# A graph layer with residual and layer norm on eight cores: x^T piece by piece, no warm-up products, x's scale signalled early, two jobs moved to ScalarE

## The chip, the cores and the metric

The kernel runs on all 8 cores of one Trainium2 chip, each core with one of the eight batches; the cores exchange nothing. Each core has TensorE (PE: products; PEld: its weight loads), VectorE (DVE), ScalarE (ACT), GpSimd (POOL) and SyncE (SP: DMA issue). The metric is the device time of the slowest core in microseconds, the median of several executions. Before the change it is 197.12 us.

## The reference

Per batch, x is 1024 x 512. Two projections of x give two kernels over all pairs of rows, both causal and without the diagonal (here "causal" is a 0/1 adjacency matrix, about 0.4% ones plus the diagonal):

```python
z_l = x @ W_lang.T;  z_g = x @ W_grav.T;  v = x @ W_V.T
zn  = z_l / max(norm(z_l), EPS)
A_l = max(zn @ zn.T, 0) * not_eye
A_g = exp(-d2(z_g) / (2 sigma^2)) * not_eye       # d2: squared distances of rows
K   = w * rows_to_one(A_l * adj) + (1 - w) * rows_to_one(A_g * adj)
y   = layernorm(x + (K @ v) @ W_O.T, eps=1e-5)
```

## The kernel before

It is written engine by engine with hand-placed semaphores, so the order of each engine's work is the order of its code, and an instruction that waits holds up all that stand behind it on its engine. Most products are made in three float16 passes (a high and a low part of each operand).

**Setup.** x^T (`xT32`, two halves of 512 columns by four chunks of 128 rows) comes in six pieces on ACT's DMA queue, W_lang^T in four pieces on SP's. In HBM x^T is laid out as half, partition, chunk, column, so in a one-chunk piece each partition's 2 KB run stands 8 KB from the next. TensorE first does 12 transposes of the identity (`WARM_UP`), then `left_first_half` (L537): 16 float32 products of raw x by raw W_lang, behind each pair of pieces. Between them stand two transposes (`spread_top`, L581) that spread the maxima of W_lang and of x to all partitions. From x's maximum VectorE makes the power-of-two scale `sx` (L786 to L788) and then the factor `fraw` (L864) that undoes the missing scales; one signal, `scale_ready`, is given by `fraw` and releases ScalarE's `split_x` (L641, high halves of x) and `z_hi` (L652, which uses `fraw`), then VectorE's `split_x` (L846) and `z_lo` (L838), then TensorE's `left_second_half` (L558). Its fourth column of products needs a bank that the first `z_lo` frees. After that come the other projections, the product of W_V and W_O, the Gram matrices' diagonal blocks, and the projections `vo` (L406).

**Rows.** The loop over eight blocks of 128 rows (i = 0 to 7) makes both Gram rows on TensorE (L444), column sums (`degrees`, L482), spreads of row coefficients (`spread_coef`, L493), and three blocks late the output row (`out_row`, L513). VectorE has, per row: `mask_l` (L984, L987), `coefficients` (L1000 to L1004), from row 4 the residual of an output row (`residual`: L1049 and the layer norm's moments by L1052 and L1055), `distances` (L966), `form_k` (L1010), `mask_g` (L973, L975), `add_low` (L1037), `row_lo` (L1020), `scale_low` (L1029). ScalarE has the exponentials (L700), `scale_exponent` (L706, after the coefficients), `row_hi` (L728), `copy_coef` (L714), `low_column` (L735) and `normalise` (L741). GpSimd has, per row: `masked_norms` (L1162), `low_l_norms` (L1169: the low left tiles, a row of the lower triangle kept transposed, times 1/norm), `accumulate` for both kernels (L1182), `scale_low` (L1190), `split_low` (L1197) and `layer_norm` (L1203 to L1212). An output row's bank is freed for the row after next when its residual has been taken (`out_drained`).

**End.** The last output row is made in two halves of columns; its moments come from VectorE, its power from GpSimd, its normalisation and two stores from VectorE and SP.

Of the kernel before, what the change touches and what calls it, by code (L numbers as in the profile page):

```python
# [41 lines left out]
DMA = 16  # L42
WARM_UP = 12
HI, LO = 0, 1
# [4 lines left out]
def program(nc, x, xT, adj, WlT, Wg_blocks, Wv, WoT, gate_logit, log_sigma, y):  # L49
# [70 lines left out]
    with ExitStack() as ctx:  # L120
# [3 lines left out]
        def signal(name):  # L124
            return ctx.enter_context(nc.semaphore(name))
# [57 lines left out]
        coef = sb("coef", [P, NT, 2])  # L183
        stats = sb("stats", [P, NT, 2, 6])
        mv = sb("mv", [P, NT, 2])
        lnp = sb("lnp", [P, NT, 3])
# [18 lines left out]

        x_hi = [signal(f"x_half{h}_hi") for h in range(HALVES)]
        w_hi = signal("w_hi")
# [3 lines left out]
        e_scaled = signal("e_scaled")  # L211
        coef_b_ready = signal("coef_b_ready")
        k_hi_ready = signal("k_hi_ready")
        low_hi = signal("low_hi")
        y_ready = signal("y_ready")

# [30 lines left out]
        rmask_ready = signal("rmask_ready")  # L247
        low_l_ready = signal("low_l_ready")
        acc_ready = [signal("acc_l_ready"), signal("acc_g_ready")]
# [135 lines left out]
        def _(pe):  # L385
# [82 lines left out]
            def degrees(i):  # L468

                if i == 0:  # L470

                    pe.wait_ge(low_l_ready, 1)
# [111 lines left out]
            pe.wait_ge(ident_ready, 1)  # L584
            for n in range(WARM_UP):
                nc.tensor.transpose(row_ps[0][:, n % (BANK // P) * P:(n % (BANK // P) + 1) * P], ident[:], ident[:])

            left_first_half()
# [44 lines left out]
        @block.scalar  # L633
        def _(act):
            for n, (h, c0, c1) in enumerate(x_pieces):
                nc.scalar.dma_start(xT32[:, h, c0:c1, :], xT[h, :, c0:c1, :]).then_inc(x_loaded[n], DMA)

# [58 lines left out]
            def exponent(i):  # L696
# [33 lines left out]
            def low_column(i):  # L730
# [18 lines left out]
            v_hi(2)  # L749
            exponent(0)  # L750
            for i in range(NT):
                if i < LAST:
                    scale_exponent(i)
# [14 lines left out]
                for r in normalise_in_row[i]:  # L768
                    normalise(r)
            low_column(LAST)  # L770
            for r in rest(normalise_in_row)[:-1]:
                normalise(r)

        @block.vector
        def _(dve):
# [247 lines left out]
            def scale_low(i):  # L1023

                dve.wait_ge(low_l_ready, i + 1)
                dve.wait_ge(coef_b_ready, i + 1)
# [13 lines left out]
            def residual(i):  # L1040
# [6 lines left out]
                for n, (src, cols) in enumerate(parts):  # L1047
                    dve.wait_ge(out_ready, i + n + 1)
                    nc.vector.scalar_tensor_tensor(rows[:, i, cols], src, bc[:, 4:5], rows[:, i, cols],  # L1049
                                                   ALU.mult, ALU.add).then_inc(out_drained, 1)  # L1050
                    dve.wait_ge(out_drained, i + n + 1)
                    last = nc.vector.bn_stats(stats[:, i, n, :], rows[:, i, cols])  # L1052
                link(last)
                moments = stats[:, i, 0:len(parts), :].rearrange("p n s -> p (n s)")
                nc.vector.bn_aggr(mv[:, i, :], moments).then_inc(mv_ready, 1)  # L1055

# [53 lines left out]
            for cols in halves_of_d:  # L1110
                nc.vector.tensor_scalar(rows[:, LAST, cols], rows[:, LAST, cols], mv[:, LAST, 0:1], lnp[:, LAST, 1:2],
                                        ALU.subtract, ALU.mult).then_inc(y_half_ready, 1)

        @block.gpsimd
        def _(pool):
# [48 lines left out]

            def low_l_norms(i):

                pool.wait_ge(gram_drained[L], i + 2)
                row = low_row(L, i)
                nc.gpsimd.tensor_scalar(row, row, rn[:, i:i + 1], 1.0, ALU.mult, ALU.mult).then_inc(low_l_ready, 1)  # L1169

            def accumulate(i, k):

                pool.wait_ge((low_l_ready, low_g_ready)[k], i + 2)
                if i == 0:
# [25 lines left out]
            def layer_norm(i):  # L1200

                pool.wait_ge(mv_ready, i + 1)
                nc.gpsimd.tensor_scalar(lnp[:, i, 0:1], mv[:, i, 1:2], LN_EPS, 1.0, ALU.add,  # L1203
                                        ALU.mult).then_inc(pool_link, 1)
                pool.wait_ge(pool_link, 2 * i + 1)
# [3 lines left out]
                else:  # L1209
                    power.then_inc(pool_link, 1)  # L1210
                    pool.wait_ge(pool_link, 2 * i + 2)
                    nc.gpsimd.tensor_scalar(lnp[:, i, 2:3], mv[:, i, 0:1], lnp[:, i, 1:2], -1.0, ALU.mult,  # L1212
                                            ALU.mult).then_inc(ln_ready, 1)
# [9 lines left out]
            for t, run in low_diagonal(L):  # L1223
                last = nc.gpsimd.tensor_tensor(run, run, rn[:, t].unsqueeze(2).broadcast_to([P, HALF, P]), ALU.mult)
            last.then_inc(low_l_ready, 1)

# [3 lines left out]
            for i in range(NT):  # L1230
                if i + 1 < LAST:
                    masked_norms(i + 1)
                if i < LAST:
                    low_l_norms(i)
                    accumulate(i, L)
# [54 lines left out]
```

## Time and profile before

| | us |
|---|---|
| times of three runs | 197.55, 196.13, 197.12 |
| median | 197.12 |
| the profiled execution's own time | 196.61 |
| its span, slowest core (core 2) | 194.9 |
| outside the span | 1.7 |
| spans of the other cores | 192.7 to 194.3 |
| DVE, ACT, POOL busy on core 2 | 148.1, 60.8, 97.2 |

A span runs from a core's first to its last instruction. "Busy" counts an instruction from start to end, waits for a memory port included. In a timeline each row has its start, its duration, engine, line, operation and operands; "[0.52 <-issue]" behind a row is the engine's idle time ahead of it and what ended it. In the list of waits the three numbers are the total, the count and the longest.

### The profile page before, as it was taken

The page shows a single profiled execution, that of the slowest core. Times are in us where ns is not written, and L with a number is a line of the kernel's source. Part 1 is how long each engine was busy: PE and PEld are TensorE (multiplying, and loading weights), DVE is VectorE, ACT ScalarE, POOL GpSimd, SP SyncE. Part 2 cuts the span into 40 slices and gives each one's busy share as a digit, 9 for nine tenths or more (in the row PEclk, how much of TensorE's full clock was granted, in tenths as well). Part 3 has the DMA queues.
Part 4 walks back from the last instruction along what each step waited for, and adds up shares of the span by engine and source line. Part 5 has one row for each costly group of instructions (what it writes and reads, how often), then busy time and mean ns, then how long its engine had stood idle before and what let it go on. Part 6 is the DMA issues. An engine that isn't in the chain of part 4 may idle for free.

```text
span 194.9 us, 2800 instructions; the slowest of 8 cores (192.7 to 194.9 us)
## 1 busy us (share of the span) xinstructions
PE 179.5 (92%) x1050; PEld 98.0 (50%) x1050; DVE 148.1 (76%) x267; ACT 60.8 (31%) x100; POOL 97.2 (50%) x115
## 2 busy tenths in 40 slices
PE   5399969999999999999999999999999997998990
PEld 4144414443444479844665564545464653543570
DVE  0370789789793236999798989989999999969343
ACT  0200572781572214023205315151413133443310
POOL 1000795093000000035199958788685988898721
PEclk9999999999999999999999999999999999999999
DMA  6989989900000000000000221119911202011231
GB/s 83 275 291 227 229 348 370 309 25 0 2 0 3 0 0 3 0 3 2 0 0 3 47 47 37 25 22 167 330 29 27 44 13 67 14 54 59 76 140 54
DMA packets 13469, 16.69 MB, mean 86 GB/s; under 512 B 8336, under 2 KB 8592, under 8 KB 13328
## 3 DMA queue, kind: packets, MB, share of 16 engines
q1 hardware_dynamic: 11552, 12.32, 23.3%
q10 hardware_dynamic: 1904, 4.19, 7.1%
q8 instruction: 8, 0.13, 0.3%
q14 instruction: 5, 0.04, 0.1%
HBM read 12.58 MB, written 2.10 MB: 75 GB/s over the span
## 4 chain that ended last, share of the span: by engine, by line
PE 53%; DVE 30%; issue 6%; ACT 5%; DMA 4%; POOLq 0%; DVEq 0%; POOL 0%
PE banks L406 17%; PE banks L444 15%; PE banks L513 12%; PE banks L537 6%; DMA xT<-xT 4%; DVE wpart L791 3%; DVE k_row L1020 2%; DVE low_l L1029 2%; DVE xs L846 2%; ACT xs L641 1%; DVE zl L838 1%; DVE sq L926 1%; DVE xpart L791 1%; DVE wvo L830 1%; ACT wg L646 1%
## 5 line engine op out<-in xcount | busy, mean ns | idle before, releaser
L444 PE MATMUL banks<-zg 128*128 128x128 f16 (+3 forms) x216 | 25.0, 272 | 0.0
L444 PE MATMUL banks<-zl 128*128 128x128 f16 (+3 forms) x216 | 24.9, 272 | 0.0
L513 PE MATMUL banks<-vo,wg 128*128 128x512 f16 (+1 forms) x120 | 21.6, 336 | 0.7 <-issue 0.7
L513 PE MATMUL banks<-vo,wl 128*128 128x512 f16 x96 | 21.7, 379 | 0.5 <-DVE vo L936 0.5
L406 PE MATMUL banks<-wvo,xs 128*128 128x512 f16 x96 | 22.0, 379 | 0.1
L406 PE MATMUL banks<-xs,wg 128*128 128x512 f16 x96 | 21.0, 379 | 0.0
L1219 POOL TENSOR_TENSOR norm<-sq,half 128x8 f32<-128x8 f32 x1 | 1.7, 1667 | 38.6 <-DVE sq L926 38.6
L537 PE MATMUL banks<-xT,low_l 128*128 128x512 f32 x32 | 17.3, 698 | 3.4 <-DMA xT<-xT 3.4
L444 PEld LDWEIGHTS banks<-zl 128*128 128x128 f16 x216 | 16.3, 98 | 8.1
L444 PEld LDWEIGHTS banks<-zg 128*128 128x128 f16 x216 | 16.4, 100 | 7.2
L513 PEld LDWEIGHTS banks<-vo,wg 128*128 128x128 f16 x120 | 11.6, 98 | 9.2 <-issue 1.1
L1162 POOL TENSOR_TENSOR rmask<-mask,rn_b 128x896 f32<-128x896 f32 (+6 forms) x7 | 9.6, 1378 | 11.9 <-DVE low_l L987 7.2
L406 PEld LDWEIGHTS banks<-xs,wg 128*128 128x128 f16 x96 | 9.4, 98 | 11.1
L513 PEld LDWEIGHTS banks<-vo,wl 128*128 128x128 f16 x96 | 9.3, 99 | 10.8 <-DVE vo L936 0.9
L406 PEld LDWEIGHTS banks<-wvo,xs 128*128 128x128 f16 x96 | 9.3, 98 | 10.6 <-DVE vo L936 0.6
L706 ACT ACTIVATE e_row<-e_row,coef 128x896 f32<-128x896 f32 (+6 forms) x7 | 5.1, 723 | 30.3 <-DVE coef L1004 30.3
L791 DVE TENSOR_REDUCE wpart<-low_l 128x1 f32<-128x512 f32 (+1 forms) x8 | 7.5, 946 | 8.2 <-DMA low_l<-WlT 8.2
L537 PEld LDWEIGHTS banks<-xT,low_l 128*128 128x128 f32 x32 | 7.0, 227 | 12.3 <-issue 8.4
L558 PE MATMUL banks<-xs,wl 128*128 128x512 f16 x48 | 10.8, 379 | 1.9 <-ACT xs L641 1.3
L1130 POOL TENSOR_SCALAR low_g_late<-low_l,wscale 128x512 f32<-128x512 f32 x4 | 2.7, 698 | 19.3 <-DVE wscale L788 19.3
L1190 POOL TENSOR_TENSOR xT<-xT,coef_b 128x512 f32<-128x512 f32 (+3 forms) x8 | 11.0, 1378 | 0.8 <-ACT coef_b L714 0.8
L1037 DVE TENSOR_TENSOR low_l<-low_l,xT 128x512 f32<-128x512 f32 (+3 forms) x8 | 9.5, 1187 | 1.4 <-POOL low_g_late L1190 1.4
(146 smaller groups left out, 320.7 us busy)
## 6 DMA issues: line engine op xcount, KB each, us to landing
mask<-adj SPq DMA_DIRECT2D x1, 4096.0 KB, 23.0
xs<-x ACTq DMA_DIRECT2D x1, 2048.0 KB, 10.3
y<-xs SPq DMA_DIRECT2D x7, 256.0 KB, 2.1
low_l<-WlT SPq DMA_DIRECT2D x4, 256.0 KB, 8.5
xT<-xT ACTq DMA_DIRECT2D x4, 256.0 KB, 8.9
xT<-xT ACTq DMA_DIRECT2D x2, 512.0 KB, 10.3
low_l<-Wg_blocks SPq DMA_DIRECT2D x2, 512.0 KB, 4.4
low_l<-Wv SPq DMA_DIRECT2D x2, 512.0 KB, 9.8
```

The costliest lines, as they stand in the source:

```text
L406: last = nc.tensor.matmul(out, left(a, c), right(b, c), start=(n == 0), stop=(n == len(passes) - 1))
L444: last = nc.tensor.matmul(gram[k][:, place], z[k][:, l, c, tokens], z[k][:, r, c, others], start=(c == 0 and n == 0), stop=(c == DC - 1 an ...
L513: last = nc.tensor.matmul(out, left[:, a, j, :], vo[:, b, j, cols], start=(n == 0), stop=(n == len(passes) - 1))
L537: last = nc.tensor.matmul(setup_bank(c), w32[WL][:, d, c * P:(c + 1) * P], xT32[:, 0, d, :], start=(d == 0), stop=(d == DC - 1))
L558: last = nc.tensor.matmul(setup_bank(RAW + c), wl[:, a, d, c * P:(c + 1) * P], xs[:, b, d, halves[1]], start=(d == 0 and n == 0), stop=(d ...
L706: nc.scalar.activation(part, part, ACT.Identity, scale=coef[:, i, G:G + 1]).then_inc(e_scaled, 1)
L791: return nc.vector.tensor_reduce(out, in_, AX_X, ALU.max, apply_absolute_value=True)
L846: nc.vector.scalar_tensor_tensor(xs[:, LO, c, halves[1]], xT32[:, 1, c, :], sx[:], xs[:, HI, c, halves[1]], ALU.mult, ALU.subtract).then_i ...
L1020: nc.vector.tensor_tensor(k_row[:, LO, part], a_row[:, i % 2, part], k_row[:, HI, part], ALU.subtract).then_inc(k_lo_ready, 1)
L1037: last = nc.vector.tensor_tensor(run, run, other, ALU.add)
L1162: nc.gpsimd.tensor_tensor(rmask[:, row], mask_up(i).rearrange("p t q -> p (t q)"), rn_b[:, (i + 1) * P:], ALU.mult).then_inc(rmask_ready, 1)
L1190: last = nc.gpsimd.tensor_tensor(run, run, factor, ALU.mult)
```

## The change

x^T is laid out in HBM so that each of the six pieces is one contiguous block. The 12 transposes of the identity go. `scale_ready` of x is given by `sx` itself, and `fraw` is made by ScalarE behind its first `split_x`, with a wait for its own result. `low_l_norms` moves from GpSimd to ScalarE, ahead of `scale_exponent`. For rows 0 to 6 VectorE's residual also gives the row's sum (`accum_out`), ScalarE makes the negative mean and the sum of squared differences (`variance`), and GpSimd takes the variance from there; VectorE's L1052 and L1055 stay for the last row alone.

```diff
-            for n in range(WARM_UP):
-                nc.tensor.transpose(row_ps[0][...], ident[:], ident[:])
...
             for n, (h, c0, c1) in enumerate(x_pieces):
-                nc.scalar.dma_start(xT32[:, h, c0:c1, :], xT[h, :, c0:c1, :]).then_inc(x_loaded[n], DMA)
+                start = (h * DC + c0) * P * BANK
+                piece = xT[start:start + (c1 - c0) * P * BANK].rearrange("(p c n) -> p c n", p=P, c=c1 - c0)
+                nc.scalar.dma_start(xT32[:, h, c0:c1, :], piece).then_inc(x_loaded[n], DMA)
...
                 if n < RAW:
                     split_x(1, n)
+                if n == 0:
+                    nc.scalar.activation(fraw[:], sx[:], ACT.Identity, scale=wscale[:, WL:WL + 1]).then_inc(fraw_ready, 1)
+                    act.wait_ge(fraw_ready, 1)
...
+            def low_l_norms(i):
+                act.wait_ge(gram_drained[L], i + 2)
+                row = low_row(L, i)
+                nc.scalar.activation(row, row, ACT.Identity, scale=rn[:, i:i + 1]).then_inc(low_l_ready, 1)
+            def variance(i):
+                act.wait_ge(out_drained, i + 1)
+                nc.scalar.activation(nmean[:, i:i + 1], row_sum[:, i:i + 1], ACT.Identity, scale=-1.0 / D).then_inc(nmean_ready, 1)
+                act.wait_ge(nmean_ready, i + 1)
+                nc.scalar.activation(squares_of[:], rows[:, i, :], ACT.Square, bias=nmean[:, i:i + 1],
+                                     accum_out=square_sum[:, i:i + 1]).then_inc(variance_ready, 1)
...
-            link(scale_from(sx[:], xtop[:], xtmp[:]))
-            nc.vector.tensor_tensor(fraw[:], wscale[:, WL:WL + 1], sx[:], ALU.mult).then_inc(scale_ready, 1)
+            scale_from(sx[:], xtop[:], xtmp[:]).then_inc(scale_ready, 1)
...
+                    if i < LAST:
+                        nc.vector.scalar_tensor_tensor(rows[:, i, cols], src, bc[:, 4:5], rows[:, i, cols], ALU.mult,
+                                                       ALU.add, accum_out=row_sum[:, i:i + 1]).then_inc(out_drained, 1)
+                        continue
...
-                nc.gpsimd.tensor_scalar(row, row, rn[:, i:i + 1], 1.0, ALU.mult, ALU.mult).then_inc(low_l_ready, 1)
...
+                    pool.wait_ge(variance_ready, i + 1)
+                    first = nc.gpsimd.tensor_scalar(lnp[:, i, 0:1], square_sum[:, i:i + 1], 1.0 / D, LN_EPS, ALU.mult, ALU.add)
```

On ScalarE, at x's scale, before: `xs` is the high half of x, `zl` the projection.

```order
L641 ACTIVATE xs<-xT,sx 128x512 [waits scale_ready]
L652 ACTIVATE zl<-banks,fraw 128x512 [waits proj_ready]
L641 ACTIVATE xs<-xT,sx 128x512
L652 ACTIVATE zl<-banks,fraw 128x512 [waits proj_ready]
L641 ACTIVATE xs<-xT,sx 128x512
```

And now:

```order
L648 ACTIVATE xs<-xT,sx 128x512 [waits scale_ready]
L672 ACTIVATE fraw<-sx,wscale 128x1
L659 ACTIVATE zl<-banks,fraw 128x512 [waits proj_ready,fraw_ready]
L648 ACTIVATE xs<-xT,sx 128x512
L659 ACTIVATE zl<-banks,fraw 128x512 [waits proj_ready]
```

The row that makes `fraw` has come in between the first two, with a wait for it behind it.

On GpSimd, in row 2 of the loop (`rmask` is the masked norms, `acc_l` and `acc_g` the running sums of the low tiles), before:

```order
L1162 TENSOR_TENSOR rmask<-mask,rn_b 128x512 [waits gram_l_drained]
L1169 TENSOR_SCALAR low_l<-low_l,rn 128x640 [waits gram_l_drained]
L1182 TENSOR_TENSOR acc_l<-acc_l,low_l 128x640 [waits acc_l_ready,low_l_ready]
L1182 TENSOR_TENSOR acc_g<-acc_g,xT 128x512 [waits acc_g_ready,low_g_ready]
L1190 TENSOR_TENSOR xT<-xT,coef_b 128x3x128 [waits coef_b_ready]
```

And now:

```order
L1199 TENSOR_TENSOR rmask<-mask,rn_b 128x512 [waits gram_l_drained]
L1216 TENSOR_TENSOR acc_l<-acc_l,low_l 128x640 [waits acc_l_ready,low_l_ready]
L1216 TENSOR_TENSOR acc_g<-acc_g,xT 128x512 [waits acc_g_ready,low_g_ready]
L1224 TENSOR_TENSOR xT<-xT,coef_b 128x3x128 [waits coef_b_ready]
L1231 TENSOR_TENSOR wl<-low_l,wl 128x256 [waits low_hi]
```

The scaling of the low tiles has gone from GpSimd; on ScalarE it now stands ahead of `scale_exponent`.

On VectorE, in row 4 (from the coefficients to the first masked row), before:

```order
L1004 TENSOR_TENSOR coef<-banks,fixed 128x2 [waits vec_link]
L1049 SCALAR_TENSOR_TENSOR xs<-banks,bc,xs 128x512 [waits out_ready,rows_loaded]
L1052 BN_STATS stats<-xs 128x6 [waits out_drained]
L1055 BN_AGGR mv<-stats 128x2 [waits vec_link]
L966 SCALAR_TENSOR_TENSOR e_row<-banks,nsq,nsq_b 128x256 [waits gram_g_ready]
L1010 SCALAR_TENSOR_TENSOR a_row<-a_row,coef,e_row 128x384 [waits e_scaled]
L973 SCALAR_TENSOR_TENSOR low_g_late<-e_row,mask 128x256 [waits exp_done]
```

And now:

```order
L1034 TENSOR_TENSOR coef<-banks,fixed 128x2 [waits vec_link]
L1083 SCALAR_TENSOR_TENSOR xs,row_sum<-banks,bc,xs 128x512 [waits out_ready,rows_loaded]
L996 SCALAR_TENSOR_TENSOR e_row<-banks,nsq,nsq_b 128x256 [waits gram_g_ready]
L1040 SCALAR_TENSOR_TENSOR a_row<-a_row,coef,e_row 128x384 [waits e_scaled]
L1003 SCALAR_TENSOR_TENSOR low_g_late<-e_row,mask 128x256 [waits exp_done]
```

The two rows of moments have gone, and the residual has a second output.

## Rows read from the trace of the kernel before

**Rows 1.** The page: its first line, and busy time, share and instructions.

```profile
span 194.9 us, 2800 instructions; the slowest of 8 cores (192.7 to 194.9 us)
...
PE 179.5 (92%) x1050; PEld 98.0 (50%) x1050; DVE 148.1 (76%) x267; ACT 60.8 (31%) x100; POOL 97.2 (50%) x115
```

**Rows 2.** Waits of PE, core 2: who for whom, total us, times, longest.

```profile
PE banks L537 <- DMA xT<-xT: 3.4, 1, 3.4
...
PE banks L493 <- DVE coef L1004: 1.4, 1, 1.4
...
PE banks L513 <- issue: 0.7, 1, 0.7
...
PE banks L513 <- DVE vo L936: 0.5, 1, 0.5
```

**Rows 3.** Timeline, core 2, the first products: start, us, engine, line, names, idle ahead.

```profile
7.15 0.69 DVE L791 TENSOR_REDUCE wpart<-low_l 128x1 f32<-128x512 f32 x1 [7.15 <-DMA low_l<-WlT]
...
7.80 0.50 PEld L537 LDWEIGHTS banks<-xT,low_l 128*128 128x128 f32 x2 [3.81 <-DMA low_l<-WlT]
...
13.94 0.20 PEld L537 LDWEIGHTS banks<-xT,low_l 128*128 128x128 f32 x1 [0.52 <-issue]
14.38 0.19 PEld L537 LDWEIGHTS banks<-xT,low_l 128*128 128x128 f32 x1 [0.24 <-issue]
```

**Rows 4.** Timeline, core 1, the same stretch.

```profile
7.42 0.69 DVE L791 TENSOR_REDUCE xpart<-xT 128x1 f32<-128x512 f32 x1 [1.35 <-DMA xT<-xT]
...
8.04 0.30 PEld L537 LDWEIGHTS banks<-xT,low_l 128*128 128x128 f32 x1 [0.24 <-issue]
...
8.86 0.34 PEld L537 LDWEIGHTS banks<-xT,low_l 128*128 128x128 f32 x1 [0.52 <-issue]
```

**Rows 5.** Windows, core 4: stretch, length, five engines' busy, granted clock, DMA share, GB/s.

```profile
8.00:10.00 2.00, 1.84 (x3) 0.84 (x4) 0.69 (x1) 0.00 (x0) 0.00 (x0) 0.56 1.02 378
```

**Rows 6.** Timeline, core 2, from x's scale to TensorE's second start; last, a one-column row.

```profile
24.40 0.16 DVE L788 RECIPROCAL sx<-xtmp 128x1 f32<-128x1 f32 x1
24.59 1.16 DVE L864 TENSOR_TENSOR fraw<-wscale,sx 128x1 f32<-128x1 f32 x1
25.79 0.72 ACT L641 ACTIVATE xs<-xT,sx 128x512 f16<-128x512 f32 x1 [2.49 <-DVE fraw L864]
26.41 0.67 ACT L652 ACTIVATE zl<-banks,fraw 128x512 f16<-128x512 f32 x1
...
27.32 0.74 DVE L838 SCALAR_TENSOR_TENSOR zl<-banks,fraw,zl 128x512 f16<-128x512 f32 x1
...
28.11 5.57 PE L558 MATMUL banks<-xs,wl 128*128 128x512 f16 x25 [0.66 <-DVE zl L838]
...
42.05 0.23 ACT L682 ACTIVATE gtmp<-gate 128x1 f32<-128x1 f32 x1
```

**Rows 7.** Timeline, core 2, row 2 of the loop: ScalarE, GpSimd and VectorE.

```profile
128.30 0.83 ACT L706 ACTIVATE e_row<-e_row,coef 128x640 f32<-128x640 f32 x1 [4.48 <-DVE coef L1004]
...
128.68 0.80 POOL L1169 TENSOR_SCALAR low_l<-low_l,rn 128x640 f32<-128x640 f32 x1
...
129.56 2.02 POOL L1182 TENSOR_TENSOR acc_l<-acc_l,low_l 128x640 f32<-128x640 f32 x1
...
130.19 1.95 DVE L973 SCALAR_TENSOR_TENSOR xT<-e_row,mask 128x512 f32<-128x512 f32 x1
...
132.06 0.68 DVE L975 SCALAR_TENSOR_TENSOR e_row<-e_row,mask 128x512 f32<-128x512 f32 x1
```

**Rows 8.** Timeline, core 2, VectorE: an accumulator's read, row 4's moments, a late residual.

```profile
142.35 0.08 DVE L975 DVE_READ_ACCUMULATOR e_row<-e_row,mask 128x1 f32 x1
...
148.52 0.69 DVE L1052 BATCH_NORM_STATS2 stats<-xs 128x6 f32<-128x512 f32 x1
...
149.25 0.18 DVE L1055 BATCH_NORM_AGGREGATE mv<-stats 128x2 f32<-128x6 f32 x1
...
178.22 0.74 DVE L1049 SCALAR_TENSOR_TENSOR xs<-banks,bc,xs 128x512 f32<-128x512 f32 x1
```

More of the change, by code:

```diff
@@ L42 @@
 DMA = 16
-WARM_UP = 12
 HI, LO = 0, 1
@@ L183, in program @@
         coef = sb("coef", [P, NT, 2])
-        stats = sb("stats", [P, NT, 2, 6])
-        mv = sb("mv", [P, NT, 2])
+        stats = sb("stats", [P, 2, 6])
+        mv = sb("mv", [P, 2])
+        row_sum = sb("row_sum", [P, LAST])
+        nmean = sb("nmean", [P, LAST])
+        squares_of = sb("squares_of", [P, D], F16)
+        square_sum = sb("square_sum", [P, LAST])
         lnp = sb("lnp", [P, NT, 3])
@@ L214, in program @@
         low_hi = signal("low_hi")
+        nmean_ready = signal("nmean_ready")
+        variance_ready = signal("variance_ready")
         y_ready = signal("y_ready")
@@ L769, in _ @@
                     normalise(r)
+                for r in residual_in_row[i]:
+                    variance(r)
             low_column(LAST)
             for r in rest(normalise_in_row)[:-1]:
+                if r + 1 < LAST:
+                    variance(r + 1)
                 normalise(r)
@@ L1023, in scale_low @@
             def scale_low(i):
-                dve.wait_ge(low_l_ready, i + 1)
+                if i == 0:
+                    dve.wait_ge(low_l_diag_ready, 1)
+                else:
+                    dve.wait_ge(low_l_ready, i)
                 dve.wait_ge(coef_b_ready, i + 1)
@@ L1051, in residual @@
                     dve.wait_ge(out_drained, i + n + 1)
[L1052 to L1055, printed above, removed]
+                    last = nc.vector.bn_stats(stats[:, n, :], rows[:, i, cols])
+                if i == LAST:
+                    link(last)
+                    nc.vector.bn_aggr(mv[:], stats[:].rearrange("p n s -> p (n s)")).then_inc(mv_ready, 1)
             dve.wait_ge(mask_ready, 1)
@@ L1110, in _ @@
             for cols in halves_of_d:
-                nc.vector.tensor_scalar(rows[:, LAST, cols], rows[:, LAST, cols], mv[:, LAST, 0:1], lnp[:, LAST, 1:2],
+                nc.vector.tensor_scalar(rows[:, LAST, cols], rows[:, LAST, cols], mv[:, 0:1], lnp[:, LAST, 1:2],
                                         ALU.subtract, ALU.mult).then_inc(y_half_ready, 1)
@@ L1163, in masked_norms @@
                                         ALU.mult).then_inc(rmask_ready, 1)
-            def low_l_norms(i):
-                pool.wait_ge(gram_drained[L], i + 2)
-                row = low_row(L, i)
-                nc.gpsimd.tensor_scalar(row, row, rn[:, i:i + 1], 1.0, ALU.mult, ALU.mult).then_inc(low_l_ready, 1)
             def accumulate(i, k):
-                pool.wait_ge((low_l_ready, low_g_ready)[k], i + 2)
+                if k == L:
+                    pool.wait_ge(low_l_ready, i + 1)
+                else:
+                    pool.wait_ge(low_g_ready, i + 2)
                 if i == 0:
@@ L1200, in layer_norm @@
             def layer_norm(i):
-                pool.wait_ge(mv_ready, i + 1)
-                nc.gpsimd.tensor_scalar(lnp[:, i, 0:1], mv[:, i, 1:2], LN_EPS, 1.0, ALU.add,
-                                        ALU.mult).then_inc(pool_link, 1)
+                if i < LAST:
+                    pool.wait_ge(variance_ready, i + 1)
+                    first = nc.gpsimd.tensor_scalar(lnp[:, i, 0:1], square_sum[:, i:i + 1], 1.0 / D, LN_EPS, ALU.mult, ALU.add)
+                else:
+                    pool.wait_ge(mv_ready, 1)
+                    first = nc.gpsimd.tensor_scalar(lnp[:, i, 0:1], mv[:, 1:2], LN_EPS, 1.0, ALU.add, ALU.mult)
+                first.then_inc(pool_link, 1)
                 pool.wait_ge(pool_link, 2 * i + 1)
@@ L1224, in _ @@
                 last = nc.gpsimd.tensor_tensor(run, run, rn[:, t].unsqueeze(2).broadcast_to([P, HALF, P]), ALU.mult)
-            last.then_inc(low_l_ready, 1)
+            last.then_inc(low_l_diag_ready, 1)
             pool.wait_ge(spread_read, 2 * HALVES)
@@ L1259, in blocks, with x_by_pieces @@
         return np.ascontiguousarray(np.asarray(w).reshape(D // P, P, D // P, P).transpose(0, 3, 2, 1))
+    def x_by_pieces(rows):
+        blocks_of_x = rows.reshape(N // BANK, BANK, D // P, P).transpose(0, 3, 2, 1)
+        pieces = [blocks_of_x[0][:, c:c + 1] for c in range(D // P)]
+        pieces += [blocks_of_x[1][:, c:c + 2] for c in range(0, D // P, 2)]
+        return np.ascontiguousarray(np.concatenate([piece.reshape(-1) for piece in pieces]))
     NT = N // P
@@ L1279 @@
         "x": np.ascontiguousarray(x[core]),
-        "xT": np.ascontiguousarray(x[core].reshape(N // BANK, BANK, D // P, P).transpose(0, 3, 2, 1)),
+        "xT": x_by_pieces(x[core]),
         **shared,
```

13 lines of the change are left out of this document (8 added, 5 removed).

## The prediction

> **What bounds the kernel now.** I read the page first. TensorE is busy 92% of a span of 194.9 us, VectorE 76%, and the eight cores' spans lie between 192.7 and 194.9 [rows 1]. So the time is TensorE's chain plus what TensorE waits for, and the second view is its list of waits [rows 2]. Four waits are left that this change can reach: 3.4 us for the first piece of x^T, 1.4 us at L493 for VectorE's `coef` of row 6, 0.5 us ahead of the first output row for VectorE's last `vo`, and 0.7 us at L513 near the end. Between these TensorE runs without a pause, so a microsecond won by another engine counts only up to the next of these waits; a microsecond won by TensorE before the rows shifts all that follows, as the other engines take their pace from it.
>
> The third view is the timeline of the start. On core 2, the slowest, VectorE has W_lang's first piece at 7.15 us, and TensorE loads its first product at 7.80, when x's piece has come [rows 3]. Each float32 product is two loads. At 13.94 the idle time ahead of a load is still 0.52, at 14.38 it is 0.24: there the spacing is 0.44 us, half of the 0.82 that core 1's rows show while slow [rows 4]. So core 2 spent 6.1 us at half pace, which cost it half of that, 3.1 us. Core 4's window from 8 to 10 us has a mean granted clock of 0.56, near the lower of the two levels (1.2 of 2.4 GHz) [rows 5]. Core 1 is the other kind: its load at 8.04 had full spacing, the next one, 0.82 us later, had not [rows 4]; there the warm-up's clock was still up at the first product and then fell. All that comes later takes nearly the same time on every core, so what separates the spans is when the first product starts and how long it runs at the lower level.
>
> The fourth view is the timeline at x's scale [rows 6], the fifth that of the rows [rows 7, 8].
>
> **The change part by part.**
>
> *x's scale signalled ahead of its product.* `sx` is ready at 24.40 + 0.16 = 24.56. The product `fraw` has one column, as `sx` has, but took 1.16 us, 1.0 longer than `sx`, beside GpSimd's split of W_lang. ScalarE's first `split_x` started at 25.79, 0.04 after it, and `z_hi` 0.62 after that [rows 6]. Now `split_x` starts at 24.60, `fraw` on ScalarE at 25.22 and ends at 25.45 (0.23, from the one-column ScalarE row). With 0.1 for the wait on its own result, an estimate from the gaps between these rows, `z_hi` runs from 25.55 to 26.22 (0.67), `z_lo` from 26.27 to 27.01 (0.74), and TensorE's second start, which stood behind `z_lo` at 28.11, comes at about 27.06: 1.05 earlier. VectorE's own `split_x` lies ahead of `z_lo` and may be held by GpSimd as `fraw` was, up to 1.0, of which about 0.15 is slack. Bounds: 1.17 (all of `fraw`) and 0.2. I take **0.9**, as the one `split_x` of before beside the same GpSimd work shows little of such a hold: from `z_lo`'s start at 27.32 it can be read that it was done 0.71 after its release.
>
> *x^T piece by piece.* The same bytes in the same runs of 2 and 4 KB; what changes is the distance of the runs in HBM, 8 KB before and 2 KB now for the one-chunk pieces. W_lang's pieces are contiguous already and have the same size and start, so they are the nearest row: on core 2 x came 0.65 after W (7.15 against 7.80), on core 1 VectorE stood idle 1.35 behind a reduction of 0.69, so x came 2.0 after W [rows 3, 4]. If the distance is the cause, x comes when W does; if the queue or the sharing of the DMA engines is, nothing changes. Bounds 0 and 1.3 (midway between the two lags; on core 2 itself 0.65). I take **0.6**. All of it counts, because TensorE has nothing to do before.
>
> *No warm-up.* On core 2 the first product ran at half pace in spite of it, so there it removes nothing. On core 1 about 0.8 us of full pace goes (from 8.04 to 8.86 and what lay ahead of it), worth 0.4; but every core other than core 2 has at least 0.6 in hand (194.9 against 194.3). I take **0**. Its bounds are those of luck with the clock: had core 2 risen as early as its neighbours, the next slowest core would bound, 0.6 below; and a core that loses the 0.4 may become the slowest.
>
> *Low left tiles on ScalarE.* GpSimd loses one instruction per row (0.80 in row 2), and ScalarE gets it ahead of `scale_exponent`. ScalarE stood idle 4.48 us there waiting for `coef` [rows 7], and the new instruction is released by the end of `mask_l`, one set of coefficients ahead; its width is that of L706, so 0.83 in row 2, against about 0.95 of coefficients. Its cover is this idle time; without it `form_k` would be late by at most the 0.83. What it gives: L973 took 1.95 in row 2 where the same width (L975) takes 0.68, because it came at 130.19 while GpSimd's `acc_l` ran from 129.56 to 131.58 [rows 7]. `acc_l` now starts 0.88 earlier. Not all of that reaches VectorE, since `form_k`, just ahead of L973, may now stand behind it: between nothing and 0.8 per row, I take 0.4 each in rows 2 and 3 (0.8) and nothing in rows 4 and 5, where the residual lies between.
>
> The Trainium skill ("SBUF — State Buffer", section "Who interferes with whom") says that a VectorE instruction with two SBUF inputs and a GpSimd instruction that reads SBUF shut each other out for the whole instruction, and that the order of issue decides who waits. The 1.95 against 0.68 agrees. By that rule alone the hold is moved from L973 to `form_k` and the 0.8 would be 0; it speaks for the second rival below.
>
> *Moments on ScalarE.* VectorE's rows 4 to 7 lose L1052 and L1055: 148.52 to 149.43, 0.91 per row, less a read of the accumulator, 0.08 [rows 8]: 0.83. ScalarE gets 0.23 + 0.72 (the rows of one column and of 512) at the end of each row, where it waits for the next `coef`; a read of its accumulator is in no row, between 0 and 0.23. GpSimd's `layer_norm` waits for this instead of L1055, behind its `split_low`, which covers it. For the last row nothing changes.
>
> *The sum on TensorE's waits.* Up to its last `vo` VectorE gains 0.4 of row 2: of the 0.5 wait, 0.4 goes. Up to `coef` of row 6 VectorE gains 0.8 + 2 x 0.83 = 2.5 and needs 0.5 + 1.4 = 1.9 to keep ahead of TensorE: the 1.4 goes, and the rest of the 0.5 may stay. Together **1.8** (bounds 0, if the holds only move and grow, and 1.9, since TensorE cannot gain more than it waits). The 0.7 at the end ends when the residual of row 4 has been taken: 178.22 + 0.74 = 178.96 [rows 8]. That residual stands behind `add_low(7)`, which waits for GpSimd; VectorE gains another 1.66 in rows 6 and 7, TensorE comes 1.8 earlier. I take half, **0.3** (0 to 0.7).
>
> Sum: 0.9 + 0.6 + 0 + 1.8 + 0.3 = 3.6. Against the profiled execution's own 196.61 (span 194.9 and 1.7 around it) that is 193.0; against the median of the three runs, 0.5 higher, 193.5. I predict **193.1**.
>
> **The rivals.**
>
> *x lands as before.* The rest stands: 193.1 + 0.6 = 193.7. For it: on core 2 W itself came at 7.15, so both were slow to start. Chance 0.22.
>
> *The holds move.* If GpSimd's earlier `acc_l` holds `form_k` for 0.4 more per row in rows 2 to 5 than L973 gains, VectorE's 1.66 from two rows of moments is spent (4 x 0.4 = 1.6) and the waits of 0.5, 1.4 and 0.7 stay; then only the setup counts, 1.5: 195.1 to 195.2. It decides from 0.4 per row on. For it: GpSimd is as near behind VectorE in row 2 as the rows show. Against: GpSimd has 0.8 less to do per row in all. Chance 0.17.
>
> *More from the start.* x comes 1.3 earlier and all cores leave the lower level as early as the faster ones: another 0.7 + 0.6, 191.8. Chance 0.12.
>
> *The clock, on the other side.* Without the warm-up TensorE stays at the lower level through all 28 loads ahead of x's spread instead of the 7 of core 2 (6.1 / 0.82): 21 x (0.82 - 0.44) = 8.0 more, 201.1. It takes back the whole gain from about 9 more slow loads on (3.6 / 0.38), that is if the lower level lasts 13 us or longer after the first product. Against it: core 2's products alone brought its clock up after 6.1 us, when nothing of its warm-up was left. Chance 0.04.
>
> The Trainium skill ("TensorE: Matmul & The Clock Gate", part "The HAM clock gate") says that the array is throttled by default and sustained activity releases it. By that rule the removed transposes are activity that no longer counts; core 1's first loads agree, core 2's do not show any use of it.
>
> **How the numbers follow.** The forecast has 0.45 (own range 192.3 to 193.9), the rivals 0.22, 0.17, 0.12 and 0.04. About 1% is what a measurement of this kernel can tell from no change: faster means below 195.15. The forecast, the first and the third rival lie below it, and a third of the second: 0.83 with a little taken off for what I have not seen, 0.81. Within 1%: the rest of the second rival and small clock losses, 0.15. Slower: 0.04. From 191.5 to 195.2 the range takes in all but the outer parts of the third and second rival and the fourth.
>
> **What would show it.** `split_x` should start 0.04 after `sx`, and TensorE's second start about 2.8 after the start of the reciprocal that makes it (now 3.7). x's first reduction should follow W's at once on most cores. The spacing of the first products should halve about 6 us after the first at the latest, as on core 2. L973 should be near 0.7 in row 2 and `form_k` below 1.2. TensorE's waits at L493 and for `vo` should be gone. I am wrong if ScalarE's `scale_exponent` comes more than 0.3 after `coef`, if `form_k` takes 1.5 or more in several rows, if GpSimd waits for the variance ahead of `layer_norm`, or if a core stays at the lower level beyond 10 us.

## The result, and the profile after

Four runs of the changed kernel took 191.44 us in the median (190.50 to 191.52), against 197.3 for the kernel before. The ratio is 0.970, with an interval of 0.965 to 0.975. So the change gains 5.9 us, 2.3 more than the sum of the prediction's terms (3.6), and the time lies just below the range that the prediction gave (191.5 to 195.2).

The page of the changed kernel, its first line and the busy times, answers to [rows 1]. The second fence is TensorE's complete list of waits on core 5, the slowest (who for whom, total us, times, longest), and answers to [rows 2].

```profile
span 188.8 us, 2792 instructions; the slowest of 8 cores (185.8 to 188.8 us)
...
PE 175.5 (93%) x1038; PEld 95.5 (51%) x1038; DVE 139.1 (74%) x259; ACT 71.9 (38%) x129; POOL 89.3 (47%) x108
```

```profile
PE banks L544 <- DMA xT<-xT: 6.2, 1, 6.2
PE banks L565 <- DVE zl L869: 0.8, 1, 0.8
PE banks L588 <- DVE wmax L826: 0.5, 1, 0.5
```

On this core the waits at L493, for `vo` and at L513 are gone (core 0 alone keeps 0.3 for `coef`). The wait for x^T is longer in the list because there are no transposes ahead of it: TensorE stands from 0 to 6.2, where before its first product began at 7.80 on the slowest core. VectorE gave up 9.0 us, GpSimd 7.9, and ScalarE took 11.1.

The timeline of the start on core 5 (start, us, engine, line, names, idle ahead) answers to [rows 3]:

```profile
4.95 0.69 DVE L822 TENSOR_REDUCE wpart<-low_l 128x1 f32<-128x512 f32 x1 [4.95 <-DMA low_l<-WlT]
6.13 0.69 DVE L822 TENSOR_REDUCE xpart<-xT 128x1 f32<-128x512 f32 x1 [0.49 <-DMA xT<-xT]
6.21 0.50 PEld L544 LDWEIGHTS banks<-xT,low_l 128*128 128x128 f32 x2 [6.21 <-issue]
...
9.79 0.34 PEld L544 LDWEIGHTS banks<-xT,low_l 128*128 128x128 f32 x1 [0.52 <-issue]
...
10.55 0.19 PEld L544 LDWEIGHTS banks<-xT,low_l 128*128 128x128 f32 x1 [0.43 <-issue]
...
10.98 0.19 PEld L544 LDWEIGHTS banks<-xT,low_l 128*128 128x128 f32 x1 [0.24 <-issue]
```

Here is the first surprise: not only x comes earlier, W_lang does too (4.95, against 7.15 in [rows 3]), although nothing was done to it. The half pace, read from the spacing of the loads, ends 4.3 us after the first load (10.55). The granted clock on record doesn't show it: from 5 to 10 us it reads 1.00 on all eight cores of the changed kernel, also where the loads stand 0.85 apart.

The timeline at x's scale answers to [rows 6]:

```profile
21.86 0.16 DVE L819 RECIPROCAL sx<-xtmp 128x1 f32<-128x1 f32 x1
22.06 0.72 ACT L648 ACTIVATE xs<-xT,sx 128x512 f16<-128x512 f32 x1 [1.29 <-DVE sx L819]
22.68 0.28 ACT L672 ACTIVATE fraw<-sx,wscale 128x1 f32<-128x1 f32 x1
22.88 0.86 DVE L877 SCALAR_TENSOR_TENSOR xs<-xT,sx,xs 128x512 f16<-128x512 f32 x1 [0.86 <-ACT xs L648]
...
23.72 0.75 DVE L869 SCALAR_TENSOR_TENSOR zl<-banks,fraw,zl 128x512 f16<-128x512 f32 x1
...
24.52 0.82 PE L565 MATMUL banks<-xs,wl 128*128 128x512 f16 x3 [0.79 <-DVE zl L869]
```

TensorE's second start comes 2.66 after the start of `sx`'s reciprocal; it was 3.71. Row 2 of the loop answers to [rows 7]:

```profile
124.00 0.83 ACT L716 ACTIVATE low_l<-low_l,rn 128x640 f32<-128x640 f32 x1 [4.08 <-DVE low_l L1017]
...
124.91 0.83 ACT L722 ACTIVATE e_row<-e_row,coef 128x640 f32<-128x640 f32 x1
...
125.27 1.55 POOL L1216 TENSOR_TENSOR acc_l<-acc_l,low_l 128x640 f32<-128x640 f32 x1
...
126.02 1.48 DVE L1040 SCALAR_TENSOR_TENSOR a_row<-a_row,coef,e_row 128x640 f32<-128x640 f32 x1
...
127.42 0.68 DVE L1003 SCALAR_TENSOR_TENSOR xT<-e_row,mask 128x512 f32<-128x512 f32 x1
```

ScalarE's new instruction lies in its idle time. The instruction of L973, 1.95 before, takes 0.68 (now L1003), and `form_k` (L1040) takes 1.48. In the same row of the kernel before, on core 2, it took 0.87:

```profile
129.32 0.87 DVE L1010 SCALAR_TENSOR_TENSOR a_row<-a_row,coef,e_row 128x640 f32<-128x640 f32 x1
```

Read per core from the two timelines and averaged over the eight, the gain splits like this (us):

| stretch | before | after | gain |
|---|---|---|---|
| start to W's first reduction | 6.35 | 4.77 | 1.58 |
| start to the first product | 7.64 | 5.17 | 2.47 |
| start to `sx` | 23.13 | 20.76 | 2.37 |
| `sx` to the `coef` transposes of row 0 (L493, now L500) | 83.37 | 82.67 | 0.70 |
| these to those of row 7 | 62.40 | 60.11 | 2.29 |
| from there to TensorE's end | 19.45 | 18.60 | 0.85 |
| TensorE's end to the span's end | 5.33 | 5.22 | 0.11 |
| span | 193.68 | 187.36 | 6.32 |

The last five gains add up to that of the span.

### The profile page after: what moved, and what is told of

Its sections match the earlier page's. It is cut to its first block, busy times and chain, and to the rows that moved or that the text cites. A ratio compares the mean times of both kernels' runs of the same rounds, so it can differ in the third digit from the quotient of the medians.

```text
span 188.8 us, 2792 instructions; the slowest of 8 cores (185.8 to 188.8 us)
## 1 busy us (share of the span) xinstructions
PE 175.5 (93%) x1038; PEld 95.5 (51%) x1038; DVE 139.1 (74%) x259; ACT 71.9 (38%) x129; POOL 89.3 (47%) x108
## 4 chain that ended last, share of the span: by engine, by line
PE 51%; DVE 29%; DMA 9%; ACT 5%; issue 3%; POOLq 0%; DVEq 0%; POOL 0%; ACTq 0%
PE banks L413 18%; PE banks L451 16%; PE banks L520 10%; DMA wg<-k_row 6%; PE banks L544 6%; DVE wpart L822 4%; DMA xT<-xT 3%; DVE low_l L1070 2%; DVE k_row L1050 2%; DVE xs L877 2%; DVE low_l L1062 2%; ACT xs L648 2%; DVE zl L869 1%; DVE sq L956 1%; DVE xpart L822 1%
## 5 line engine op out<-in xcount | busy, mean ns | idle before, releaser
L544 PE MATMUL banks<-xT,low_l 128*128 128x512 f32 x32 | 16.3, 666 | 6.2 <-DMA xT<-xT 6.2
L413 PEld LDWEIGHTS banks<-xs,wg 128*128 128x128 f16 x96 | 9.4, 98 | 11.1
L716 ACT ACTIVATE low_l<-low_l,rn 128x896 f32<-128x896 f32 (+6 forms) x7 | 5.0, 719 | 22.0 <-DVE low_l L1017 22.0
```

Source lines behind the costliest of these rows:

```text
L413: last = nc.tensor.matmul(out, left(a, c), right(b, c), start=(n == 0), stop=(n == len(passes) - 1))
L544: last = nc.tensor.matmul(setup_bank(c), w32[WL][:, d, c * P:(c + 1) * P], xT32[:, 0, d, :], start=(d == 0), stop=(d == DC - 1))
L716: nc.scalar.activation(row, row, ACT.Identity, scale=rn[:, i:i + 1]).then_inc(low_l_ready, 1)
```

## The experiments

All ran on other occasions than the comparison above, and TensorE's granted clock was lower in a part of each profile: 0.81 to 0.87 in the mean from 20 to 30 us in all kernels, where the two profiles above show 1.00. The kernel before took 198.59 us beside the first four, 199.84 beside the second four, 199.53 beside the last four. So ratios are compared.

**The old layout in the changed kernel.**

```diff
-                start = (h * DC + c0) * P * BANK
-                piece = xT[start:start + (c1 - c0) * P * BANK].rearrange("(p c n) -> p c n", p=P, c=c1 - c0)
-                nc.scalar.dma_start(xT32[:, h, c0:c1, :], piece).then_inc(x_loaded[n], DMA)
+                nc.scalar.dma_start(xT32[:, h, c0:c1, :], xT[h, :, c0:c1, :]).then_inc(x_loaded[n], DMA)
...
```

The host's arrangement of x^T goes back with it.

> The changed kernel with x^T laid out as before (pieces cut from rows of 8 KB), every other edit kept. Theory (the distance between a piece's 2 KB runs slowed x's transfers and, on the shared DMA engines, W's as well): the first product starts 2 to 2.5 us later again, x's first piece lands about 0.7 us behind W's and W's at 6.3 instead of 4.8 us (mean over the cores); 193.5 to 194 us. Rival (the start gained by the missing warm-up, or by the edits of the scale): no change, 191.4 us, W's first piece at about 4.8.

195.40 us, ratio 0.984 (0.982 to 0.987). W's first reduction is at 6.28 in the mean and the first product at 7.77, as in the kernel before. x's first reduction again starts 1.4 behind W's in the mean (1.2 before; 0.7 in the changed kernel, where on seven cores it follows W's with no idle time between, 0.6 after its start). On core 0:

```profile
5.62 0.69 DVE L820 TENSOR_REDUCE wpart<-low_l 128x1 f32<-128x512 f32 x1 [5.62 <-DMA low_l<-WlT]
6.78 0.69 DVE L820 TENSOR_REDUCE xpart<-xT 128x1 f32<-128x512 f32 x1 [0.48 <-DMA xT<-xT]
6.86 0.50 PEld L544 LDWEIGHTS banks<-xT,low_l 128*128 128x128 f32 x2 [6.86 <-issue]
```

The rival falls. With all other edits in, the layout is worth 0.984 - 0.970 = 0.014, 2.8 us, give or take 0.8 by the intervals of the two ratios.

**The new layout alone.** The kernel before with the three lines above exchanged the other way (and the host's arrangement that goes with them).

> The kernel before with x^T laid out piece by piece and nothing else changed; the twelve warm-up transposes stay. Theory: the first product starts at about 5.2 us instead of 7.6 (mean), sx's reciprocal 2.3 us earlier, 195.0 us against 197.3 before. Rival: 197.3, or 196.7 by the term of the prediction (0.6).

196.51 us, ratio 0.988 (0.984 to 0.992): 2.4 us of gain by the ratio, from the layout alone. W's first reduction comes at 4.78 in the mean, the first product at 5.11. This is the theory's number, and four times the term that I gave the edit.

The DMA packets show which transfer is slow. These are the two queues in the first 5 us (packets, MB, the time of all packets as a share of 16 engines): q10 carries x, q1 W. First the kernel before on core 2, then the changed kernel on core 5:

```profile
q10 hardware_dynamic: 87, 0.18, 34.7%
q1 hardware_dynamic: 117, 0.23, 24.6%
...
q1 hardware_dynamic: 212, 0.40, 37.0%
q10 hardware_dynamic: 149, 0.28, 19.0%
```

Over all cores, x's first 128 packets of 2 KB took 0.24 us each in the mean in all six profiled kernels with the old layout, and 0.09 to 0.11 in the seven with contiguous pieces. W's took 0.13 to 0.15 and 0.11 to 0.14, so W's own packets were hardly slower. But fewer of them went through: the two queues together moved 0.48 to 0.51 MB in the first 5 us with the old layout, 0.68 to 0.82 with the new one. That x's slow packets hold up W's on the 16 engines that both use is read from these numbers.

**Another distance between the runs.** Only the host's array changes:

```diff
+    def wider(rows):
...
+        blocks_of_x = rows.reshape(N // BANK, BANK, D // P, P).transpose(0, 3, 2, 1)
+        return np.ascontiguousarray(np.pad(blocks_of_x, ((0, 0), (0, 0), (0, 1), (0, 0))))
...
-        "xT": np.ascontiguousarray(x[core].reshape(N // BANK, BANK, D // P, P).transpose(0, 3, 2, 1)),
+        "xT": wider(x[core]),
```

> The kernel before with a row of x^T in HBM lengthened from four runs of 2 KB to five (the fifth is never read), so that the runs of a piece lie 10 KB apart instead of 8 KB. Theory A (the power of two in the distance slows it): W's first piece back to about 4.8 us and 195.0 us. Theory B (any distance does, only runs that follow one another are fast): as before, 197.3 us, W's first piece at 6.3.

195.96 us, ratio 0.987 (0.984 to 0.991), which can't be told from that of contiguous pieces. W's first reduction is at 5.31 in the mean, the first product at 5.59, half a microsecond behind the contiguous pieces, and x's first packets take 0.14 us each, between 0.10 and 0.24. The runs of a piece lie a little farther apart than before; so it is not the gap between runs as such, but the distance of 8 KB that was slow. That it is slow as a power of two is not shown: 8 KB, 10 KB and contiguous pieces are all that was run. On core 3 x has come by the time W's reduction is done, with no idle time between:

```profile
5.95 0.69 DVE L791 TENSOR_REDUCE wpart<-low_l 128x1 f32<-128x512 f32 x1 [5.95 <-DMA low_l<-WlT]
6.18 0.50 PEld L537 LDWEIGHTS banks<-xT,low_l 128*128 128x128 f32 x2 [2.19 <-DMA low_l<-WlT]
...
6.55 0.68 DVE L791 TENSOR_REDUCE xpart<-xT 128x1 f32<-128x512 f32 x1
```

The Trainium skill ("DMA: Bandwidth & Descriptors", section "Latency and other measured facts") tells of copies that slow down where rows lie 2, 4 or 8 MiB apart, and of full speed when 4 KiB of padding are added to a distance of 4 MiB. It gives no figure for 8 KB; the runs here show most of the same remedy at 10 KB against 8.

**No warm-up alone.**

```diff
-WARM_UP = 12
...
-            for n in range(WARM_UP):
-                nc.tensor.transpose(row_ps[0][:, n % (BANK // P) * P:(n % (BANK // P) + 1) * P], ident[:], ident[:])
```

> The kernel before without its twelve warm-up transposes, nothing else. The prediction's step (they end 1.5 to 2.3 us ahead of the first product and buy nothing): 197.3 us, first product at 7.6 us, half-rate stretch as long as before. Rival (they helped the clock to rise): up to 0.8 us slower, 198.1, or (their end takes DMA or clock from what follows) up to 1 us faster.

198.49 us, ratio 1.001 (0.999 to 1.003). The prediction's term of 0 holds, on the old layout.

**The changed kernel again.**

> The changed kernel itself, on the same chip as the next three, as their yardstick: the ratio to before again 0.970 (0.965 to 0.975). With the runs already made, layout alone 0.988 and the other edits on the old layout 0.984: if the parts add up, 0.972; if the start's 2.4 us is only half kept once the other edits are in, 0.978.

193.91 us, ratio 0.970 (0.967 to 0.973). The gain is the same where the granted clock is lower.

**Eighteen transposes ahead of the changed kernel's first product.**

```diff
+WARM_UP = 18
...
+            for n in range(WARM_UP):
+                nc.tensor.transpose(row_ps[0][:, n % (BANK // P) * P:(n % (BANK // P) + 1) * P], ident[:], ident[:])
```

> The changed kernel with eighteen warm-up transposes ahead of the first product (about 0.22 us each from 1.57, so until about 5.5 us, which is when x's first piece lands). Theory A (the transposes raise the clock, and TensorE now goes from them into the product without a gap): no stretch of 0.85 us per product part, TensorE's share of the start 3 to 4 us shorter, and since the scale of x waits for x's transfers and VectorE more than for TensorE, 0.5 to 1.5 us faster than the changed kernel. Theory B (the time up to the scale of x is that of transfers and reductions): no change, within 0.3 us. Theory C (more work at full rate early lowers the granted clock in 15 to 60 us, as in the run with the new layout alone): slower by up to 1.5 us.

192.25 us, ratio 0.962 (0.959 to 0.965): 0.8% under the changed kernel run beside it, and the intervals don't meet. On core 5 the transposes end as the product begins, and its loads have the full spacing, 0.43, from the first on (of the eight cores only core 6 starts at half pace, for about 2 us):

```profile
1.57 3.42 PEld L594 LDWEIGHTS banks<-ident 128*128 128x128 f32 x18 [1.57 <-POOL ident L1165]
4.96 0.30 PEld L545 LDWEIGHTS banks<-xT,low_l 128*128 128x128 f32 x2
5.50 0.19 PEld L545 LDWEIGHTS banks<-xT,low_l 128*128 128x128 f32 x1 [0.24 <-issue]
5.93 0.19 PEld L545 LDWEIGHTS banks<-xT,low_l 128*128 128x128 f32 x1 [0.24 <-issue]
```

From the first product to `sx` it takes 14.46 in the mean, in the changed kernel 16.51 on the same occasion, and `sx` comes 1.41 earlier. Theory B falls: the way to `sx` leads through TensorE's queue, where the transposes of W's and x's maxima stand behind products. Theory C does not come true as a loss: the granted clock from 15 to 20 us is 0.81, but in the changed kernel it is 0.85 there already.

**Twelve and thirty transposes.** The same edit with 12 and 30.

> The changed kernel with the twelve warm-up transposes of before put back (they end at 4.4 us). With x now landing at 4.4 to 6.5 us, the gap behind them is 0 to 2 us instead of 1.5 to 4. Theory A (the gap decides): cores that start at once run the first product at full pace, those that wait 2 us don't; the slowest core counts, so 0.5 to 1 us faster than the changed kernel, between it (0.970) and eighteen transposes (0.962). Theory B (the missing warm-up cost nothing, as on the old layout): 0.970.

> The changed kernel with thirty warm-up transposes instead of eighteen (they end between 6.3 and 7.3 us, by the last six of the eighteen, 0.11 to 0.2 us each). Theory A (every core then starts its product without a gap, the late ones too): the slowest core's first product runs at full pace, 0.962 or up to 0.5 us better. Theory B (the product starts up to 2 us later on cores whose x lands at 4 us, and these become the slowest): 0.965 to 0.970.

Twelve: 193.35 us, ratio 0.969 (0.966 to 0.971), no difference from the changed kernel that can be told. Core 2, which starts at 4.36, takes 13.8 to `sx`; core 1, which starts at 7.17, takes 16.5, and the late cores set the time. Thirty: 193.71 us, 0.970 (0.967 to 0.973). Every core takes 14.3, but the first product starts at 7.24 in the mean instead of 5.2, and the two cancel. Eighteen lie between the two losses: they end at 5.0 to 5.3 us, and the first product starts at 5.86 in the mean.

**The rows of x later.** x's rows, 2 MB that the residual needs, are fetched in row 2. In the changed kernel their transfer is issued just ahead of the transposes of `k_row`; the edit puts it behind them:

```diff
-                    if t == LAST:
-                        nc.scalar.dma_start(rows, x.rearrange("(t p) d -> p t d", p=P)).then_inc(rows_loaded, DMA)
                 if i > 0:
                     low_column(i - 1)
+                if i == V_FIRST - 1:
+                    nc.scalar.dma_start(rows, x.rearrange("(t p) d -> p t d", p=P)).then_inc(rows_loaded, DMA)
```

> The changed kernel with ScalarE's transfer of x's rows (2 MB) issued some 2.5 us later, behind the transposes of k in row 2 as it was in the kernel before. Theory: ScalarE's wait of 4.1 us for the transpose of k in row 3 and VectorE's idle time of about 2 us there go, and the time stays (TensorE did not wait there): within 0.3 us of the changed kernel. Rival (the wait eats slack that later rows need): 0.5 to 1 us faster.

195.34 us, ratio 0.977 (0.974 to 0.980): 0.7% slower than the changed kernel. Both expectations fall. ScalarE's wait goes, and another one comes, on VectorE. First the changed kernel run beside it, then this one, core 5 in row 3:

```profile
130.06 0.39 ACTq L792 DMA_DIRECT2D xs<-x  x1
...
130.19 13.38 SPq L368 DMA_TRANSPOSE wg<-k_row  x4
...
140.47 0.62 ACT L744 CAST k_row<-a_row 128x512 f16<-128x512 f32 x1 [2.48 <-DMA wg<-k_row]
```

```profile
131.10 15.49 SPq L368 DMA_TRANSPOSE wg<-k_row  x4
...
132.97 0.39 ACTq L793 DMA_DIRECT2D xs<-x  x1
...
144.70 0.69 DVE L1049 TENSOR_TENSOR k_row<-a_row,k_row 128x512 f16<-128x512 f32 x1 [2.89 <-DMA wg<-k_row]
...
147.88 0.19 PEld L500 LDWEIGHTS banks<-ident,coef 128*128 128x128 f32 x2 [0.94 <-DVE coef L1033]
```

`k_row`'s low part waits for a transpose that runs beside the 2 MB of rows (the DMA engines are busy to 0.99 from 138 to 145 us). Issued 1.9 us behind the first transposes instead of 0.1 ahead of them, the transfer makes that transpose end later too. VectorE then gives `coef` too late and TensorE waits. In the changed kernel run beside it the wait of 2.5 us lies on ScalarE, ahead of the same slot, and VectorE's own is 0.2. In the mean over the cores this costs TensorE 0.17 here; more, 0.41, is lost from row 5 to 6, where all eight cores wait for `coef` of row 6 again (0.06 to 0.43). What makes that one late was not traced.

**The moments alone.**

```diff
...
-                    last = nc.vector.bn_stats(stats[:, i, n, :], rows[:, i, cols])
...
-                nc.vector.bn_aggr(mv[:, i, :], moments).then_inc(mv_ready, 1)
...
+                for r in residual_in_row[i]:
+                    variance(r)
```

> The kernel before with the residual's moments taken from VectorE (sum with the residual's own instruction, squares on ScalarE) and nothing else. Theory: VectorE's two 0.7 us instructions a row leave rows 4 to 7, the waits at L493 (1.4 us) and at the tail (0.7) shrink: 0.5 to 1.5 us faster than before, 195.8 to 196.8 of 197.3. Rival (only the row tiles of low_l on ScalarE relieve TensorE): no change.

198.04 us, ratio 0.990 (0.987 to 0.994). Two of core 5's waits show what it reached and what not: `coef` of row 6 is down from 1.4 to 0.4, `vo` is untouched.

```profile
PE banks L519 <- DVE vo L954: 0.5, 1, 0.5
...
PE banks L499 <- DVE coef L1022: 0.4, 1, 0.4
```

**The low left tiles alone.**

```diff
-                nc.gpsimd.tensor_scalar(row, row, rn[:, i:i + 1], 1.0, ALU.mult, ALU.mult).then_inc(low_l_ready, 1)
...
+                nc.scalar.activation(row, row, ACT.Identity, scale=rn[:, i:i + 1]).then_inc(low_l_ready, 1)
...
```

> The kernel before with only the scaling of low_l's row tiles moved from GpSimd to ScalarE. The moments alone gave 0.990 and the layout alone 0.988; the changed kernel 0.970, and the early scale should give 0.995. If the parts add up, 0.997 is left for this one (0.5 us: the wait at vo). Rival A (it frees GpSimd, and TensorE's 1.4 us at L493 goes with this edit as well as with the moments): 0.993. Rival B (it hangs ScalarE's exponents behind VectorE's drain): 1.000 to 1.005.

198.84 us, ratio 0.996 (0.993 to 0.999). It is the other way round: the wait for `vo` is in no core's list any more, that for `coef` of row 6 stays on five cores. Core 3:

```profile
PE banks L494 <- DVE coef L1014: 1.4, 1, 1.4
PE banks L514 <- issue: 0.7, 1, 0.7
```

The two edits part the loop between them. The means over the cores from one row's `coef` transposes to the next, and from the last to TensorE's end:

| | rows 2 to 3 | rows 5 to 6 | row 7 to the end |
|---|---|---|---|
| before | 9.66 | 8.07 | 19.45 |
| low left tiles alone | 9.01 | 7.42 | 19.45 |
| moments alone | 9.67 | 7.06 | 19.09 |
| both (changed kernel) | 9.01 | 6.57 | 18.60 |

**x's scale early, alone.**

```diff
...
-            link(scale_from(sx[:], xtop[:], xtmp[:]))
-            nc.vector.tensor_tensor(fraw[:], wscale[:, WL:WL + 1], sx[:], ALU.mult).then_inc(scale_ready, 1)
+            scale_from(sx[:], xtop[:], xtmp[:]).then_inc(scale_ready, 1)
...
+                if n == 0:
+                    nc.scalar.activation(fraw[:], sx[:], ACT.Identity, scale=wscale[:, WL:WL + 1]).then_inc(fraw_ready, 1)
+                    act.wait_ge(fraw_ready, 1)
```

> The kernel before with only the signal of x's scale moved ahead of its product (fraw computed on ScalarE inside the first setup job). The prediction's term: TensorE's second start 2.7 us after the start of sx's reciprocal instead of 3.7, 0.9 us faster than before (0.2 to 1.2), ratio 0.995. Rival (another wait behind it, ScalarE's, takes it over): no change, 1.000.

200.52 us, ratio 1.005 (1.003 to 1.007): slower, which neither expectation allowed. Two things are in it. The first is at the scale; core 0:

```profile
23.54 4.94 POOL L1138 TENSOR_TENSOR wl<-low_g_late,wl 128x512 f16<-128x512 f32 x4
24.90 0.16 DVE L792 RECIPROCAL sx<-xtmp 128x1 f32<-128x1 f32 x1
25.10 0.72 ACT L642 ACTIVATE xs<-xT,sx 128x512 f16<-128x512 f32 x1 [1.73 <-DVE sx L792]
25.93 1.53 DVE L850 SCALAR_TENSOR_TENSOR xs<-xT,sx,xs 128x512 f16<-128x512 f32 x1 [0.86 <-ACT xs L642]
...
27.38 0.74 DVE L842 SCALAR_TENSOR_TENSOR zl<-banks,fraw,zl 128x512 f16<-128x512 f32 x1
```

ScalarE starts at once, but VectorE's `split_x`, 0.79 in the kernel without the warm-up, takes 1.53 beside GpSimd's split of W, and `z_lo` starts 2.50 after the start of `sx`'s reciprocal in the mean. Without the edit `fraw` took the hold (0.80 in the mean) and `z_lo` started 2.57 after the reciprocal: nothing is gained. The changed kernel run again shows the same (1.56, 2.51). In the first profiles `fraw` took 1.16 before and `split_x` 0.86 after, and `z_lo` came 1.06 earlier. What differs is where VectorE meets GpSimd: its `split_x` comes 2.0 us after GpSimd's four products began in the first profile of the changed kernel, 2.4 here. The run with twelve transposes has both side by side: 0.75 to 0.84 on the three cores where it comes 2.0 to 2.1 us after that, 1.5 on the five where it comes 2.4 after.

The second is at the end. SyncE waits 2.5 us for its last store, 1.5 in the kernel without the warm-up. In the last 6 us of core 0 there is an instruction packet beside the stores, which the other kernel has earlier (between 175 and 180):

```profile
q1 hardware_dynamic: 288, 0.26, 13.1%
q14 instruction: 1, 0.01, 0.6%
...
y<-xs SPq DMA_DIRECT2D x2, 128.0 KB, 2.3
```

From TensorE's end to the span's end it takes 6.22 in the mean instead of 5.33. So 0.9 us of the loss lie where the edit does not act, and without them the edit would stand at about 1.000. That the packet delays the stores, or SyncE itself, is read from its place in the trace; no run took it away.

The single edits, 0.988, 0.990, 0.996, 1.001 and 1.005, take off 2.0% together, 2.5% without that tail, and the whole 3.0%. Of the rest the last column of the table holds 0.5 us (0.85 for both, 0.36 and 0 alone); what is left is no more than the five intervals, 0.2 to 0.4% each, allow.

## Why the prediction missed

**The step that failed** is the term for x^T piece by piece, 0.6 with bounds 0 and 1.3. It took W_lang's landing as the mark ("x comes when W does") and bounded the gain by x's lag behind it. But W's own landing was part of the effect: with x's runs 8 KB apart it came at 6.3 to 7.0 in the mean of every kernel profiled, with any other layout at 4.7 to 5.3. The first product came 2.47 earlier in the mean, and 2.37 of it was left at `sx`, so nearly all of it counted, as the term's last sentence said. The experiments put 2.4 us (alone) to 2.8 us (with the rest) on it. The third rival gave more from the start as well, but by x's landing and an earlier clock alone; that it came within 0.4 of the time is luck.

**The early scale**, 0.9: in the first profiles 1.05 at TensorE's second start, of which 0.70 is left at row 0; nothing in the experiments. ScalarE's part ran as written (0.04 after `sx`, second start 2.66 after it). The price named for VectorE's `split_x`, "up to 1.0, of which about 0.15 is slack", is the term; I set it near nothing, because one instruction of before showed no hold.

**No warm-up**, 0: right on the old layout. On the new one the removal costs about 1.5 us against the eighteen transposes that fit the earlier x; the twelve of before would have given nothing either.

**The rows**, 1.8 (0 to 1.9): 2.29. The mechanism held; the intervals lost more than the listed waits (0.65 for `vo`'s 0.5, 1.50 for L493's 1.4, 0.14 in the rest), so the list of waits was no upper bound. **The tail**, 0.3 (0 to 0.7): 0.85, and 0.11 behind TensorE's end; taking half was too careful.

**The second rival** is half right. `form_k` takes the hold in row 2, 1.48 instead of 0.87, as the rule of the Trainium skill ("SBUF — State Buffer", section "Who interferes with whom") would have it, and also in row 1 (1.62 instead of 1.01) and row 3 (1.17 instead of 0.75). But L973 gives more in each of these rows, 1.57, 1.27 and 1.08, so the hold shrinks when it moves, where the rival needed it to grow by 0.4 per row. Only in row 5 is there a loss without a gain, 0.33 at `form_k` (0.87 instead of 0.54).

**The signs of being wrong.** The bound of 1.2 for `form_k` was passed in rows 0, 1 and 2 (row 0 has 1.45, and had 1.47 before); 1.5 or more, the sign that I had named, stands in row 1 alone. Core 5 was at half pace until 10.55, just beyond the 10 us named, but its first load came at 6.21 and the half pace was shorter than core 2's before (4.3 against 6.1), so the clock rival has no support. ScalarE's `scale_exponent` came 0.03 to 0.14 after `coef`. GpSimd did wait for the squares, once, near the end (2.0 us at 180.25), where TensorE still had the last rows to do. And a slip: the parts that the prediction counts as faster add up to 0.85, not 0.83.

## What to carry to other kernels

A transfer that shares the DMA engines with another is no fixed mark: if one of two queues is slow, ask what it takes from the other, and bound the gain by both landings. Where the runs of a transfer lie apart in HBM, one run with another distance is worth its time; it needs nothing but a wider array, and here 10 KB instead of 8 gave nearly all that contiguous pieces gave. And the warm-up here was worth its time only where it ended as the first data landed; when the data comes earlier or later, fit it again.

## What the hardware showed beside this

- Runs of 2 KB at a distance of 8 KB in HBM took 0.24 us a packet instead of 0.10, and the contiguous transfer beside them came 1.6 us later (6.35 against 4.77). At 10 KB a packet took 0.14, and the transfer beside came at 5.31.
- The changed kernel's granted clock was 1.00 from 15 to 175 us in its first profile; when it was run again it was 0.83 in the mean from 20 to 30 us and 1.00 from 60 us on. Against the kernel before, the gain is the same in both (0.970). Why it differs is not shown.
- An instruction packet that falls beside the last stores goes with 0.9 us more at the end, in a kernel whose edit lies at 24 us.
- ScalarE's read of its accumulator takes 0.19 us behind the 0.72 of the squares, VectorE's 0.08.
